# A fused attention and feed-forward stage: the feed-forward's first product on 64-column tiles, the turnings of x1 and x2 put side by side, the next chunk's projections moved forward in the slot

## The chip, the cores and the metric

The kernel runs on one core of a Trainium2 chip. The metric is the device time of one execution in microseconds, the median of several runs. TensorE (PE) multiplies, VectorE (DVE) and ScalarE (ACT) read the products from PSUM, GpSimd (POOL) does small work in SBUF, and SyncE (SP) issues transfers.

## The reference

Four residual stages follow each other over x of 64 batches x 64 steps x 256 columns, all in float32. The change touches the first; the others are an RNN scan, an LSTM scan and a convolution with a linear recurrence.

```python
# stage 0: attention to itself and to 4 condition tokens, a gate, a feed-forward
q, k, v = heads(z @ Wq + bq), heads(z @ Wk_is + bk_is), heads(z @ Wv_is + bv_is)   # 16 heads of 16
is_ctx = softmax(q @ k.T * scale + causal) @ v @ Wo_is + bo_is
cs_ctx = softmax(q @ k_cs.T * scale) @ v_cs @ Wo_cs + bo_cs
gate   = sigmoid([is_ctx, cs_ctx] @ Wgate + bgate)
x1     = ln(z + gate * cs_ctx + (1 - gate) * is_ctx)
x2     = ln(x1 + gelu(x1 @ W1 + b1) @ W2 + b2)      # W1 is 256 x 1024, W2 1024 x 256
x      = z + x2 @ Wout + bout
```

## The kernel before

The attention stage works on 8 chunks of 8 batches, and each chunk on 4 pairs of batches, so that a unit is 128 rows; there are 32 units. One slot handles five units at different steps: the scores of unit u, the projection of u-1, the feed-forward's first product of u-2, its second product of u-3 and the output projection of u-4. Each engine runs the slots in its own fixed program order, and semaphores join them, so the order of calls in `slot` on TensorE is the order of its work. The keys, queries and values of the next chunk are computed in the slots p == 2 and p == 3 of the current one. PSUM has 8 banks of 512 float32 columns: 0 and 1 hold scores and transposed probabilities, 2 the context, 3 the turned x1 or x2 and the output projection, 4 and 5 the projections and the next chunk's tiles, 6 and 7 the feed-forward. Four of the 36 slots only close what is open.

Of the kernel before, what the change touches and what calls it, by code (L numbers as in the profile page):

```python
# [15 lines left out]
ALU = mybir.AluOpType  # L16
ACT = mybir.ActivationFunctionType
# [4 lines left out]
P = 128  # L22
# [18 lines left out]
def cond_resid_kernel(nc, a, out):  # L41

    ctx = ExitStack()
    with ctx:
# [194 lines left out]
        def count(value):  # L239

            return max(value, 0) if isinstance(value, int) else value
# [149 lines left out]
        def before(t, end):  # L391
            return not isinstance(t, int) or t < end
# [590 lines left out]
        def opens(c):  # L983
            return not isinstance(c, int) or c < NCH
# [94 lines left out]
        def _(pe):  # L1079
# [85 lines left out]
            def query_tile(n, g, bank):  # L1165
                if since(n, 1):
                    pe.wait_ge(abias_done, PAIRS * n - 1)
                for k in range(KT):
                    x = mm(psum[:, bank + g, :], wq[:, k, g * P:(g + 1) * P], zT[:, k, :], start=k == 0, stop=k == 1)  # L1169
                x.then_inc(kq_ps, 1)  # L1170

            def value_tile(n, i):
                if i == 1:
                    pe.wait_ge(abias_done, PAIRS * n)
                elif since(n, 1):
                    pe.wait_ge(qt_done, KT * n + 1)
                else:
                    pe.wait_ge(vw_done[0], 2)
                for b in range(2):
                    for k in range(KT):  # L1180
                        x = mm(psum[:, 4 + i, b * D:(b + 1) * D], zT[:, k, (2 * i + b) * P:(2 * i + b + 1) * P],  # L1181
                               wv[:, k, :], start=k == 0, stop=k == 1)
                x.then_inc(v_ps, 1)
# [83 lines left out]
                x = mm(psum[:, 5, 0:D], cs_pT, vw[:, i, D:2 * D], start=False, stop=True)  # L1267
                x.then_inc(a_ps, 1)

            def turn(rows, turned):  # L1270
                for k in range(KT):
                    x = pe.transpose(psum[:, 3, k * P:(k + 1) * P], rows[:, k * P:(k + 1) * P], ident)  # L1272
                x.then_inc(turned, 1)

            def turn_x1(q, i):
                u = PAIRS * q + i
                pe.wait_ge(xh1, u + 1)
                pe.wait_ge(x2t_done, count(KT * (u - 1)))
                turn(ln1, x1t_ps)

            def turn_x2(q, i):
                u = PAIRS * q + i
                pe.wait_ge(xh2, u + 1)
                pe.wait_ge(xout_done, KT * u)
                turn(ln2, x2t_ps)

            def ff_up(q, i):
                u = PAIRS * q + i
                pe.wait_ge(x1t_done, KT * (u + 1))
                pe.wait_ge(y_done, u)  # L1290
                if isinstance(u, int) and u == 0:
                    pe.wait_ge(ld_w, LD_W)
                if isinstance(u, int) and u == 0:
                    pe.wait_ge(vw_done[1], 4)
                    pe.wait_ge(row_done, 2)
                if i == 3 and before(q, NCH - 2):
                    pe.wait_ge(vw_done[1], 2 * (q + 3))
                for half in range(2):
                    for j in range(4):
                        f = 4 * half + j  # L1300
                        for k in range(KT):
                            x = mm(psum[:, 6 + half, j * P:(j + 1) * P], w1[:, k, f * P:(f + 1) * P], x1T[:, k, :],  # L1302
                                   start=k == 0, stop=k == 1)
                    x.then_inc(ff_ps, 1)

            def ff_down(q, i):
# [17 lines left out]
            def slot(c, p):  # L1324
                projected, fed, summed, closed = (back(c, p, lag) for lag in (1, 2, 3, 4))
                last = not before(c, NCH - 1)
                if opens(c):
                    scores(c, p)
                if first_slot(c, p, 0):
                    gate_constants()  # L1330
                    fold_values(0)
                    value_tile(0, 0)
                    bias_rows()
                if summed:
                    ff_down(*summed)
                if fed:
                    turn_x1(*fed)
                if projected:
                    project(*projected)
                if closed:  # L1340
                    out_proj(*closed)
                if opens(c):
                    transposes(c, p)
                    if p == 0:
                        value_tile(c, 1)
                    if p == 1 and not last:
                        fold_values(c + 1)
                    if p == 2 and not last:
                        key_tile(c + 1, 0)
                    if p == 3 and not last:  # L1350
                        query_tile(c + 1, 0, 4)
                        query_tile(c + 1, 1, 4)
                    pv(c, p)
                if fed:
                    ff_up(*fed)
                if not opens(c) and p == 2:
                    pe.wait_ge(pt0_done, UNITS)
                    pe.wait_ge(pt1_done, UNITS)
                    pe.wait_ge(ctx_done, UNITS)
                    pe.wait_ge(gelu_done, FT * UNITS)  # L1360
                    mark_banks(pe, 0, 1, 2, 7)
                if summed:
                    turn_x2(*summed)
                if not opens(c) and p == 2:
                    pe.wait_ge(y_done, UNITS)
                    mark_banks(pe, 6)
                if opens(c):
                    if p == 2 and not last:
                        key_tile(c + 1, 1)
                    if p == 3 and not last:  # L1370
                        value_tile(c + 1, 0)

            pe.wait_ge(thin_done, 1)
            for bank in range(3):
# [3 lines left out]
                key_tile(0, g)  # L1378
            pe.wait_ge(ld_first, LD_FIRST)
            for g in range(KT):  # L1380
                query_tile(0, g, 6)
            pe.wait_ge(ld_cond, LD_COND)
            condition()
            gate_products()
# [13 lines left out]
        def _(dve):  # L1398
# [43 lines left out]
                for r in range(2):  # L1442
                    dve.tensor_copy(vw_stage[:, r, :], psum[:, 4 + r, :]).then_inc(vw_done[0], 1)

            def queries(n, bank):
                dve.wait_ge(scores_ps, PAIRS * n)
                for g in range(KT):
                    dve.wait_ge(kq_ps, 4 * n + 3 + g)
                    ts(qT[:, g, :], psum[:, bank + g, :], col("bq", g), None, ALU.add).then_inc(qt_done, 1)

            def values(n):
                dve.wait_ge(pv_ps, PAIRS * n)
# [99 lines left out]
            def slot(c, p):  # L1552
# [26 lines left out]
                if opens(c):  # L1579
                    if p == 0:  # L1580
                        values(c)
                    if p == 3 and not last:
                        queries(c + 1, 4)
                if projected:
                    normalise(0, ln1, *projected, rstd1, xh1)

# [2 lines left out]
            dve.memset(v_bd, 0.0).then_inc(half_done, 1)  # L1589
            dve.wait_ge(half_done, 2)  # L1590
            dve.wait_ge(ld_first, LD_FIRST)
            queries(0, 6)
            setup()
            gate_weights()
            slots(dve, slot)
# [4 lines left out]
        def _(act):  # L1600
# [52 lines left out]
            def copy_x1(q, i):  # L1653
                u = PAIRS * q + i
                act.wait_ge(x1t_ps, u + 1)
                act.wait_ge(ff_ps, 2 * u)
                for k in range(KT):
                    ac(x1T[:, k, :], psum[:, 3, k * P:(k + 1) * P], ACT.Identity, bias=col("ln1_b", k),
                       scale=col("ln1_g", k)).then_inc(x1t_done, 1)

            def copy_x2(q, i):
                u = PAIRS * q + i
                act.wait_ge(x2t_ps, u + 1)
                act.wait_ge(wout_ps, u)
                for k in range(KT):
                    ac(x2T[:, k, :], psum[:, 3, k * P:(k + 1) * P], ACT.Identity, bias=col("ln2_b", k),
                       scale=col("ln2_g", k)).then_inc(x2t_done, 1)
# [9 lines left out]
                       bias=cols[:, c0:c0 + 1]).then_inc(gelu_done, 1)  # L1677

            def slot(c, p):
                projected, fed, summed = (back(c, p, lag) for lag in (1, 2, 3))  # L1680
                last = not before(c, NCH - 1)
                if opens(c):
                    exps(c, p)
                if first_slot(c, p, 0):
                    fold_copy(0)
                    values(0)
                if fed:
                    copy_x1(*fed)
                if projected:
                    gate(*projected)  # L1690
                if opens(c):
                    copies(c, p)
                    if p == 1 and not last:
                        fold_copy(c + 1)
                    if p == 2 and not last:
                        key_tile(c + 1, 0)
                    copy_context(c, p)
                if fed:
                    gelu(*fed)
                if summed:  # L1700
                    copy_x2(*summed)
                if opens(c):
                    if p == 2 and not last:
                        key_tile(c + 1, 1)
                    if p == 3 and not last:
                        values(c + 1)

            act.wait_ge(half_done, 2)
            act.wait_ge(ld_first, LD_FIRST)
# [131 lines left out]
```

## Time and profile before

| what | value |
|---|---|
| time, median of 3 (lowest to highest) | 978.91 us (978.51 to 981.56) |
| profiled execution, its own time | 981.5 us |
| its span | 979.5 us |
| mean granted TensorE clock | 0.985 of full |
| TensorE matmul busy | 936.4 us, 96% |
| TensorE weight load busy | 801.6 us, 82% |
| VectorE busy | 553.5 us, 57% |
| ScalarE busy | 493.0 us, 50% |
| GpSimd busy | 207.4 us, 21% |
| line 470, the scans' product, share of the chain that ended last | 30% |
| lines 1302 and 1311, the feed-forward's two products, shares of that chain | 12% and 10% |

In a row of the timeline the two numbers are the start and the length in microseconds, then come the engine, the line, the operation, its tiles and how many instructions the row gathers. A matmul in float32 is carried out as two instructions, each with its own weight load (LDWEIGHTS), so that the 16 products of `ff_up` are 32 instructions; a transpose is one. Matmuls overlap their neighbours, and the end of a row is modelled; the starts of successive rows tell better what a group takes. "128*64 128x64" is a weight tile of 128 rows and 64 columns and a result of 128 x 64.

### The profile page before, as it was taken

The page shows a single profiled execution, that of the slowest core. Times are in us where ns is not written, and L with a number is a line of the kernel's source. Part 1 is how long each engine was busy: PE and PEld are TensorE (multiplying, and loading weights), DVE is VectorE, ACT ScalarE, POOL GpSimd, SP SyncE. Part 2 cuts the span into 40 slices and gives each one's busy share as a digit, 9 for nine tenths or more (in the row PEclk, how much of TensorE's full clock was granted, in tenths as well). Part 3 has the DMA queues.
Part 4 walks back from the last instruction along what each step waited for, and adds up shares of the span by engine and source line. Part 5 has one row for each costly group of instructions (what it writes and reads, how often), then busy time and mean ns, then how long its engine had stood idle before and what let it go on. Part 6 is the DMA issues. An engine that isn't in the chain of part 4 may idle for free.

```text
span 979.5 us, 33969 instructions
## 1 busy us (share of the span) xinstructions
PE 936.4 (96%) x13716; PEld 801.6 (82%) x13716; DVE 553.5 (57%) x1330; ACT 493.0 (50%) x1206; POOL 207.4 (21%) x329
## 2 busy tenths in 40 slices
PE   9779999999999999999999898999999999999797
PEld 6657878878788878778878777999999999999554
DVE  2665766856766766766766743234344343443655
ACT  1235565565655655646556453444444444443563
POOL 2022222221322222232231222111111111111410
PEclk9879999999999999999999999999999999999998
DMA  9621222221321322122221032112221100000005
GB/s 302 178 66 23 66 66 44 74 65 37 103 46 44 86 43 85 44 43 86 51 56 44 1 87 63 30 42 46 47 43 39 38 13 15 15 14 19 9 1 171
DMA packets 73308, 57.36 MB, mean 59 GB/s; under 512 B 42656, under 2 KB 57888, under 8 KB 73248
## 3 DMA queue, kind: packets, MB, share of 16 engines
q1 hardware_dynamic: 73248, 56.52, 22.2%
q8 instruction: 43, 0.70, 0.3%
q14 instruction: 17, 0.14, 0.0%
HBM read 35.39 MB, written 12.71 MB: 49 GB/s over the span
## 4 chain that ended last, share of the span: by engine, by line
PE 82%; DVE 6%; ACT 3%; issue 3%; POOL 0%; ACTq 0%; DVEq 0%; POOLq 0%
PE psum L470 30%; PE psum L1302 12%; PE psum L1311 10%; PE psum L1162 3%; PE psum L1207 3%; PE psum L1169 2%; PE psum L1181 2%; PE psum L1221 2%; PE psum L1320 2%; PE psum L1263 2%; PE psum L1266 2%; PE psum L1239 2%; PE psum L1272 1%; PE psum L1267 1%; PE psum L1264 1%
## 5 line engine op out<-in xcount | busy, mean ns | idle before, releaser
L470 PEld LDWEIGHTS psum<-arena 128*64 128x64 f32 x7744 | 290.6, 137 | 3.4 <-issue 1.9
L470 PE MATMUL psum<-arena 128*64 128x64 f32 (+1 forms) x7744 | 291.6, 238 | 1.7 <-issue 1.6
L1302 PE MATMUL psum<-arena 128*128 128x128 f32 x1024 | 122.5, 278 | 2.4 <-ACT arena L1646 1.8
L1302 PEld LDWEIGHTS psum<-arena 128*128 128x128 f32 x1024 | 116.7, 192 | 5.6 <-issue 3.4
L1311 PE MATMUL psum<-arena 128*128 128x256 f32 x512 | 118.9, 385 | 0.6 <-ACT arena L1676 0.6
L1311 PEld LDWEIGHTS psum<-arena 128*128 128x128 f32 x512 | 94.6, 190 | 13.6 <-ACT arena L1676 0.8
L1465 DVE TENSOR_REDUCE arena<-psum 128x16 f32<-128x1024 f32 x32 | 39.2, 1224 | 116.0 <-PE psum L1213 116.0
L1676 ACT ACTIVATE arena<-psum,arena 128x128 f32<-128x128 f32 x256 | 71.9, 372 | 26.7 <-PE psum L1302 26.6
L1747 POOL TENSOR_TENSOR arena<-arena 128x256 f32<-128x256 f32 x32 | 23.3, 729 | 287.1 <-DVE arena L1501 287.1
L802 ACT ACTIVATE arena<-psum 128x256 f32<-128x256 f32 x64 | 24.6, 385 | 100.4 <-PE psum L470 100.4
L653 DVE TENSOR_TENSOR arena<-arena 128x128 f32<-128x128 f32 x64 | 18.7, 292 | 86.8 <-ACT arena L802 86.8
L1620 ACT ACTIVATE arena<-arena 128x1024 f32<-128x1024 f32 x32 | 33.8, 1057 | 64.5 <-DVE arena L1472 64.5
L1651 ACT ACTIVATE arena<-arena 128x256 f32<-128x256 f32 x32 | 13.4, 417 | 96.7 <-DVE arena L1501 96.7
L1479 DVE TENSOR_REDUCE arena<-arena 128x16 f32<-128x1024 f32 x32 | 39.0, 1219 | 30.8 <-ACT arena L1620 30.8
L1764 POOL TENSOR_TENSOR arena<-arena 128x1 f32<-128x1 f32 x64 | 38.3, 598 | 76.2 <-DVE arena L1534 76.1
L927 POOL COPY arena<-arena 128x128 f32 (+1 forms) x64 | 27.0, 422 | 114.7 <-DVE arena L681 114.7
L921 POOL COPY arena<-arena 128x256 f32 (+1 forms) x32 | 20.3, 636 | 141.2 <-DVE arena L666 136.8
L1676 ACT ACT_TABLE_LOAD x30 | 38.5, 1283 | 16.6 <-PE psum L1302 16.2
L819 ACT ACTIVATE psum<-arena 128x512 f32<-128x512 f32 (+1 forms) x96 | 45.0, 511 | 0.1
L1221 PE MATMUL psum<-arena 128*128 128x128 f32 x256 | 35.1, 283 | 6.9 <-DVE arena L1485 6.9
L1485 DVE TENSOR_TENSOR arena<-arena 128x1024 f32<-128x1024 f32 x32 | 39.2, 1225 | 1.1
L1239 PEld LDWEIGHTS psum<-arena 128*32 128x32 f32 x1024 | 16.3, 110 | 28.7 <-issue 28.7
(158 smaller groups left out, 1575.4 us busy)
## 6 DMA issues: line engine op xcount, KB each, us to landing
arena<-in_xT SPq DMA_DIRECT2D x16, 512.0 KB, 4.4
vw_dram<-arena SPq DMA_DIRECT2D x32, 256.0 KB, 4.0
arena<-vw_dram SPq DMA_DIRECT2D x64, 128.0 KB, 2.7
arena<-arena SPq DMA_DIRECT2D x64, 64.0 KB, 2.4
arena<-in_x_nat SPq DMA_DIRECT2D x8, 512.0 KB, 4.2
arena<-arena SPq DMA_DIRECT2D x128, 32.0 KB, 2.9
arena<-taps_dram SPq DMA_DIRECT2D x16, 256.0 KB, 3.6
out<-arena SPq DMA_DIRECT2D x16, 256.0 KB, 2.2
```

Source lines behind the costliest of these rows:

```text
L470: x = mm(psum[COLS * c:COLS * c + COLS, bank, at:at + n], w[:, COLS * c:COLS * c + COLS], src, start=False, stop=stop, skip_group_check=True)
L819: return ac(psum[:, bank, 0:n * P].rearrange("p (g b) -> p g b", b=P), rows.unsqueeze(2).broadcast_to([P, n, P]), ACT.Copy)
L1221: pe.transpose(pT_ps[:, i, :], e[:, i * P:(i + 1) * P], ident)
L1239: x = mm(ctx_ps[32 * j:32 * j + 32, g, half * 64:half * 64 + 64], v_bd[:, 2 * p + half, 4 * g + j].rearrange("p h e -> p (h e)"), pT[:, 4 ...
L1302: x = mm(psum[:, 6 + half, j * P:(j + 1) * P], w1[:, k, f * P:(f + 1) * P], x1T[:, k, :], start=k == 0, stop=k == 1)
L1311: x = mm(psum[:, 6, 0:D], hT[:, k, :], w2[:, k, :], start=k == 0, stop=k == FT - 1)
L1465: dve.tensor_reduce(nmax, s3, AX.X, ALU.max).then_inc(nmax_done, 1)
L1479: dve.tensor_reduce(rsum, e3, AX.X, ALU.add).then_inc(rsum_done, 1)
L1485: tt(e3, e3, rinv.unsqueeze(2).broadcast_to([P, H, T]), ALU.mult).then_inc(p_done, 1)
L1620: ac(e, e, ACT.Exp, scale=SCALE).then_inc(exp_done, 1)
L1676: ac(hT[:, f, :], psum[:, 6 + f // 4, f % 4 * P:(f % 4 + 1) * P], ACT.Gelu, bias=cols[:, c0:c0 + 1]).then_inc(gelu_done, 1)
L1764: tt(rstd[:, w:w + 1], ve[:, w:w + 1], neg_half, ALU.pow).then_inc(scaled, 1)
```

## The change

`ff_up` computes each block of 128 result rows as two matmuls of 64 columns of weights, which write partitions 0 to 63 and 64 to 127 of the same bank. On TensorE `turn_x2` goes from the end of a slot to the next slot, behind `ff_down` and ahead of `turn_x1`; x1 is turned into columns 256 to 511 of bank 3, x2 into columns 0 to 255. The second key tile, and the first value tile, go ahead of `pv` in their slots; the second query tile takes the bank that the first value tile used, and waits until ScalarE has copied the values out. So a slot's last work is `pv` and `ff_up`. On ScalarE the copy of x2 moves in the same way, and the copy of the values goes ahead of the copy of the context.

```diff
             def query_tile(n, g, bank):
                 if since(n, 1):
                     pe.wait_ge(abias_done, PAIRS * n - 1)
+                    if g == 1:
+                        pe.wait_ge(v0_done, 4 * (n + 1))
                 for k in range(KT):
-                    x = mm(psum[:, bank + g, :], wq[:, k, g * P:(g + 1) * P], zT[:, k, :], start=k == 0, stop=k == 1)
+                    x = mm(psum[:, bank, :], wq[:, k, g * P:(g + 1) * P], zT[:, k, :], start=k == 0, stop=k == 1)
...
             def turn_x1(q, i):
                 u = PAIRS * q + i
                 pe.wait_ge(xh1, u + 1)
-                pe.wait_ge(x2t_done, count(KT * (u - 1)))
-                turn(ln1, x1t_ps)
+                pe.wait_ge(xout_done, count(KT * (u - 2)))
+                turn(ln1, D, x1t_ps)
...
                 for half in range(2):
+                    if i == 3 and before(q, NCH - 2):
+                        pe.wait_ge(vw_done[1], 2 * (q + 3) - 1 + half)
                     for j in range(4):
                         f = 4 * half + j
                         for k in range(KT):
-                            x = mm(psum[:, 6 + half, j * P:(j + 1) * P], w1[:, k, f * P:(f + 1) * P], x1T[:, k, :],
-                                   start=k == 0, stop=k == 1)
+                            for h in range(2):
+                                x = mm(psum[64 * h:64 * h + 64, 6 + half, j * P:(j + 1) * P],
+                                       w1[:, k, f * P + 64 * h:f * P + 64 * h + 64], x1T[:, k, :],
+                                       start=k == 0, stop=k == 1)
...
                 if summed:
                     ff_down(*summed)
+                if closed:
+                    turn_x2(*closed)
                 if fed:
                     turn_x1(*fed)
...
                     if p == 2 and not last:
                         key_tile(c + 1, 0)
+                        key_tile(c + 1, 1)
                     if p == 3 and not last:
-                        query_tile(c + 1, 0, 4)
+                        value_tile(c + 1, 0)
+                        query_tile(c + 1, 0, 5)
                         query_tile(c + 1, 1, 4)
                     pv(c, p)
...
-                if summed:
-                    turn_x2(*summed)
...
-                if opens(c):
-                    if p == 2 and not last:
-                        key_tile(c + 1, 1)
-                    if p == 3 and not last:
-                        value_tile(c + 1, 0)
...
             def copy_x2(q, i):
                 u = PAIRS * q + i
                 act.wait_ge(x2t_ps, u + 1)
+                act.wait_ge(x1t_ps, min(u + 3, UNITS) if isinstance(u, int) else u + 3)
...
+                if closed:
+                    copy_x2(*closed)
                 if fed:
                     copy_x1(*fed)
...
+                    if p == 3 and not last:
+                        values(c + 1)
                     copy_context(c, p)
                 if fed:
                     gelu(*fed)
-                if summed:
-                    copy_x2(*summed)
...
-                    if p == 3 and not last:
-                        values(c + 1)
```

## Rows read from the trace of the kernel before

**Rows 1.** Waits in front of TensorE, 240 to 500 us: total us, times, longest.

```profile
PE psum L1239 <- DVE arena L1494: 1.9, 4, 0.5
PE psum L1302 <- ACT arena L1646: 1.4, 4, 0.4
```

**Rows 2.** Timeline, parts of two slots in the middle of the attention stage.

```profile
299.92 3.84 PE L1302 MATMUL psum<-arena 128*128 128x128 f32 x32
...
303.59 0.38 PE L1272 MATMUL psum<-arena 128*128 128x128 f32 x2
...
303.81 1.89 PE L1181 MATMUL psum<-arena 128*128 128x256 f32 x8
...
313.56 1.05 PE L1320 MATMUL psum<-arena 128*128 128x128 f32 x8
...
314.45 1.04 PE L1221 MATMUL psum<-arena 128*128 128x128 f32 x8
...
338.03 0.38 PE L1272 MATMUL psum<-arena 128*128 128x128 f32 x2
...
338.34 0.41 PE L1200 MATMUL psum<-mask_r,mask_l 64*64 64x512 bf16 x4
```

**Rows 3.** Page, costliest groups: line 470; busy us, mean ns of one, idle before.

```profile
L470 PE MATMUL psum<-arena 128*64 128x64 f32 (+1 forms) x7744 | 291.6, 238 | 1.7 <-issue 1.6
```

More of the change, by code:

```diff
@@ L1175, in value_tile @@
                 elif since(n, 1):
-                    pe.wait_ge(qt_done, KT * n + 1)
+                    pe.wait_ge(abias_done, PAIRS * n - 1)
                 else:
@@ L1268, in project, with turn @@
                 x.then_inc(a_ps, 1)
-            def turn(rows, turned):
+            def turn(rows, at, turned):
                 for k in range(KT):
-                    x = pe.transpose(psum[:, 3, k * P:(k + 1) * P], rows[:, k * P:(k + 1) * P], ident)
+                    x = pe.transpose(psum[:, 3, at + k * P:at + (k + 1) * P], rows[:, k * P:(k + 1) * P], ident)
                 x.then_inc(turned, 1)
@@ L1284, in turn_x2 @@
                 pe.wait_ge(xout_done, KT * u)
-                turn(ln2, x2t_ps)
+                turn(ln2, 0, x2t_ps)
             def ff_up(q, i):
@@ L1295, in ff_up @@
                     pe.wait_ge(row_done, 2)
-                if i == 3 and before(q, NCH - 2):
-                    pe.wait_ge(vw_done[1], 2 * (q + 3))
                 for half in range(2):
+                    if i == 3 and before(q, NCH - 2):
+                        pe.wait_ge(vw_done[1], 2 * (q + 3) - 1 + half)
                     for j in range(4):
@@ L1380, in _ @@
             for g in range(KT):
-                query_tile(0, g, 6)
+                query_tile(0, g, 6 + g)
             pe.wait_ge(ld_cond, LD_COND)
@@ L1443, in fold_copy, with queries @@
                     dve.tensor_copy(vw_stage[:, r, :], psum[:, 4 + r, :]).then_inc(vw_done[0], 1)
-            def queries(n, bank):
+            def queries(n, banks):
                 dve.wait_ge(scores_ps, PAIRS * n)
@@ L1448, in queries @@
                     dve.wait_ge(kq_ps, 4 * n + 3 + g)
-                    ts(qT[:, g, :], psum[:, bank + g, :], col("bq", g), None, ALU.add).then_inc(qt_done, 1)
+                    ts(qT[:, g, :], psum[:, banks[g], :], col("bq", g), None, ALU.add).then_inc(qt_done, 1)
             def values(n):
@@ L1582, in slot @@
                     if p == 3 and not last:
-                        queries(c + 1, 4)
+                        queries(c + 1, (5, 4))
                 if projected:
@@ L1591, in _ @@
             dve.wait_ge(ld_first, LD_FIRST)
-            queries(0, 6)
+            queries(0, (6, 7))
             setup()
@@ L1657, in copy_x1 @@
                 for k in range(KT):
-                    ac(x1T[:, k, :], psum[:, 3, k * P:(k + 1) * P], ACT.Identity, bias=col("ln1_b", k),
+                    ac(x1T[:, k, :], psum[:, 3, D + k * P:D + (k + 1) * P], ACT.Identity, bias=col("ln1_b", k),
                        scale=col("ln1_g", k)).then_inc(x1t_done, 1)
@@ L1679, in slot @@
             def slot(c, p):
-                projected, fed, summed = (back(c, p, lag) for lag in (1, 2, 3))
+                projected, fed, closed = (back(c, p, lag) for lag in (1, 2, 4))
                 last = not before(c, NCH - 1)
```

## The prediction

> Where the change acts, in the 36 slots of the attention stage, the kernel is bound by TensorE's throughput: its busy share is near whole, and between 240 and 500 us the only waits listed in front of it are some for VectorE's copy of the transposed probabilities and a few for ScalarE's copies of the folded values out of banks 6 and 7 [rows 1]. So most of the gain must come from what the same multiplications cost on the array.
>
> The feed-forward's 32 instructions run from 299.92 to 303.59, 3.67 us. The output projection has the same shape, full width on both sides, and takes 0.89 us for 8, 111 ns each; 32 of those are 3.56 us. So about 0.11 us is spent where the array goes over from the 32-column tiles of the context product to the full width [rows 2]. Likewise the two transposes before the scores take 0.31 us until the scores start and only 0.22 us where full-width work follows (303.59 to 303.81): 0.09 us for going back to tiles [rows 2]. With the feed-forward on 64-column tiles between context product and scores, both changes of layout lose their place, if a pair of half-width matmuls runs side by side as fast as one of full width: 0.20 us a slot, over 32 slots 6.4 us. The turning of x2 moves ahead of the probabilities' transposes, which gives VectorE 0.2 us more of the 0.5 us that the context product waits once a chunk, and the first half of the feed-forward now waits only for the first of ScalarE's two copies, which frees the 0.35 us a chunk: over 7 chunks and 6 chunks 3.5 us [rows 1]. Against it stands a new wait of the second query tile for ScalarE's copies of the values, about 0.2 us in 7 chunks, 1.4 us. Sum: 978.9 - 6.4 - 3.5 + 1.4 = 970.4 us.
>
> The strongest way to the other side: a pair of half-width matmuls is slower than one of full width. In the recurrence the 128x64 form takes 37.7 ns for 64 rows, 75 ns a pair, where 111 ns for 128 rows would give 55 ns [rows 3]; if those 20 ns come on top of each of 32 pairs, the slot grows by 0.64 us less 0.20 us, and the kernel ends near 978.9 + 32 x 0.44 - 2.1 = 991 us.
>
> I take this for the less likely, because a half-width weight load and its matmul fit together into those 37.7 ns [rows 3], so the loads of a pair can hide behind 111 ns of streaming. Since one of the two changes of layout may stay, from 32 to 64 columns, I predict 971.0 us, 8 in 10 between 963 and 983. Chances: faster by over 0.3% 0.62, within 0.3% 0.19, slower by over 0.3% 0.19.

## The result, and the profile after

The changed kernel takes 1008.18 us (median of 4 runs, 1006.81 to 1009.71), the kernel before 978.92 us: ratio 1.0292, 95% interval 1.0273 to 1.0311. The prediction was 971.0 us. The page of the changed kernel, its head, the rows of the feed-forward's two products, L1315 the second and L1305 the first, and of line 470 (which answers to [rows 3]; busy us, mean ns of one, idle before):

```profile
span 1005.0 us, 36049 instructions
...
PE 948.6 (94%) x14740; PEld 805.9 (80%) x14740; DVE 554.9 (55%) x1330; ACT 493.6 (49%) x1206; POOL 207.9 (21%) x329
...
PEclk9989999998998997998999999999999999999998
...
q8 instruction: 83, 1.36, 0.6%
...
L470 PE MATMUL psum<-arena 128*64 128x64 f32 (+1 forms) x7744 | 292.9, 238 | 1.7 <-issue 1.6
L1315 PE MATMUL psum<-arena 128*128 128x256 f32 x512 | 125.1, 400 | 0.8 <-ACT arena L1678 0.8
L1305 PE MATMUL psum<-arena 128*64 128x128 f32 x2048 | 118.9, 274 | 0.6 <-DVE arena L1524 0.6
```

The same rows on the page of the kernel before, where the two products are L1302 and L1311:

```profile
PEclk9879999999999999999999999999999999999998
...
q8 instruction: 43, 0.70, 0.3%
...
L1302 PE MATMUL psum<-arena 128*128 128x128 f32 x1024 | 122.5, 278 | 2.4 <-ACT arena L1646 1.8
...
L1311 PE MATMUL psum<-arena 128*128 128x256 f32 x512 | 118.9, 385 | 0.6 <-ACT arena L1676 0.6
```

The scans' first product, in the kernel before and in the changed one:

```profile
613.62 2.45 PE L470 MATMUL psum<-arena 128*64 128x128 f32 x48 [1.55 <-issue]
...
638.70 3.76 PE L470 MATMUL psum<-arena 128*64 128x128 f32 x48 [1.56 <-issue]
```

Four things are to be seen. Line 470 is where it was, so the loss lies in front of the scans: their first product starts at 638.70 us, before at 613.62, and this 25.1 us is nearly all of the 25.5 us by which the span grew. (The medians lie 29.3 us apart: the profiled execution of before was the slowest of its runs, 981.56 us, and that of the changed kernel the fastest, 1006.81 us.) The product that was changed, L1305, is not busier than L1302 was (118.9 against 122.5 us), but L1315, which the diff leaves alone, went from 118.9 to 125.1 us. The clock row has dips in the middle of the stage that before lacks. And the queue that brings instructions moved 83 packets of 16 KB, before 43.

The same part of the timeline as in [rows 2], in a lap of the loop away from its ends:

```profile
325.35 1.05 PE L1324 MATMUL psum<-arena 128*128 128x128 f32 x8
326.24 1.04 PE L1223 MATMUL psum<-arena 128*128 128x128 f32 x8
...
329.04 0.65 PE L1241 MATMUL psum<-arena 128*32 128x64 f32 x32
329.63 3.71 PE L1305 MATMUL psum<-arena 128*64 128x128 f32 x64
333.27 0.41 PE L1202 MATMUL psum<-mask_r,mask_l 64*64 64x512 bf16 x4
```

The 64 half-width instructions go from 329.63 to 333.27, 3.64 us where 32 of full width took 3.67. Nothing is slower here. What is new shows in the waits in front of TensorE from 40 to 640 us (total, times, longest), answering to [rows 1]:

```profile
PE psum L1202 <- issue: 14.8, 4, 3.8
...
PE psum L1241 <- DVE arena L1495: 5.6, 9, 1.2
...
PE psum L1209 <- issue: 1.7, 2, 1.4
```

L1202 is the first product of a slot's scores. It waits four times, for nothing that the profile names. The middle chunks c = 2 to 6 are a loop in every engine's program, five laps with four jumps back, and all four waits stand at a jump. One of them in TensorE's timeline, then the same microseconds by windows (busy us and count of each engine, granted clock, DMA share, GB/s):

```profile
305.32 3.71 PE L1305 MATMUL psum<-arena 128*64 128x128 f32 x64
312.64 0.41 PE L1202 MATMUL psum<-mask_r,mask_l 64*64 64x512 bf16 x4 [3.61 <-issue]
312.86 1.02 PE L1209 MATMUL psum<-arena 64*64 64x256 f32 x10
315.31 1.13 PE L1209 MATMUL psum<-arena 64*64 64x256 f32 x6 [1.43 <-issue]
316.37 0.64 PE L1215 MATMUL psum<-arena 128*64 128x32 f32 x8
316.94 5.54 PE L1315 MATMUL psum<-arena 128*128 128x256 f32 x16
322.32 0.60 PE L1274 MATMUL psum<-arena 128*128 128x128 f32 x4
```

```profile
core 0: us, PE busy (x) PEld busy (x) DVE busy (x) ACT busy (x) POOL busy (x), PEclk, DMA share, GB/s
...
309.00:312.60 3.60, 0.04 (x2) 0.00 (x0) 0.00 (x0) 2.43 (x5) 0.00 (x0) 1.00 0.00 0
312.60:315.40 2.80, 1.32 (x17) 0.72 (x20) 0.00 (x0) 0.00 (x0) 0.00 (x0) 0.72 0.02 6
315.40:318.00 2.60, 2.60 (x17) 1.60 (x18) 0.94 (x1) 0.00 (x0) 0.00 (x0) 0.50 0.00 0
318.00:320.00 2.00, 2.00 (x6) 1.65 (x5) 1.68 (x4) 0.42 (x1) 0.00 (x0) 0.50 0.03 8
320.00:322.00 2.00, 2.00 (x9) 1.67 (x9) 1.33 (x3) 0.78 (x2) 0.00 (x0) 0.83 0.00 0
322.00:324.00 2.00, 2.00 (x13) 1.77 (x12) 1.79 (x5) 1.04 (x3) 0.00 (x0) 1.00 0.00 0
```

For comparison, a slot of the same kernel without a jump in front of it:

```profile
366.87 0.41 PE L1202 MATMUL psum<-mask_r,mask_l 64*64 64x512 bf16 x4
...
368.43 3.72 PE L1315 MATMUL psum<-arena 128*128 128x256 f32 x16
371.98 0.60 PE L1274 MATMUL psum<-arena 128*128 128x128 f32 x4
```

The jump shown costs in three ways. The array idles for 3.61 us. After ten instructions of L1209 it idles for another 1.43 us, in the midst of products that wait for no semaphore. And after those pauses the granted clock is 0.50 (1.2 instead of 2.4 GHz) until about 321 us, so that the second product of the feed-forward, 16 instructions, takes 5.38 us from its start to the next row instead of 3.55. From the scores' start to L1274 it is 9.68 us here, 5.11 us in the slot at 366.87, a loss of 4.57 us, with the first wait 8.2 us. The other three jumps are alike in the first wait, 3.55 to 3.80 us, and differ behind it: the granted clock is 0.50 from their first scores on, and only one of them has another wait listed, of 0.25 us.

The starts of the scores at p == 0 give the laps:

| kernel | five laps, us | sum |
|---|---|---|
| before | 70.26, 70.25, 70.24, 70.24, 70.25 | 351.24 |
| changed | 73.01, 76.66, 77.83, 78.02, 72.57 | 378.09 |

### The profile page after: what moved, and what is told of

Read it like the earlier page. It is cut to its first block and busy times, and to the rows that moved or that the text cites. A ratio compares the mean times of both kernels' runs of the same rounds, so it can differ in the third digit from the quotient of the medians.

```text
span 1005.0 us, 36049 instructions
## 1 busy us (share of the span) xinstructions
PE 948.6 (94%) x14740; PEld 805.9 (80%) x14740; DVE 554.9 (55%) x1330; ACT 493.6 (49%) x1206; POOL 207.9 (21%) x329
## 5 line engine op out<-in xcount | busy, mean ns | idle before, releaser
L470 PEld LDWEIGHTS psum<-arena 128*64 128x64 f32 x7744 | 291.9, 138 | 3.4 <-issue 1.9
L1315 PE MATMUL psum<-arena 128*128 128x256 f32 x512 | 125.1, 400 | 0.8 <-ACT arena L1678 0.8
L1305 PE MATMUL psum<-arena 128*64 128x128 f32 x2048 | 118.9, 274 | 0.6 <-DVE arena L1524 0.6
L1305 PEld LDWEIGHTS psum<-arena 128*64 128x64 f32 x2048 | 111.2, 137 | 3.9 <-ACT arena L1647 0.8
L1315 PEld LDWEIGHTS psum<-arena 128*128 128x128 f32 x512 | 99.0, 199 | 15.9 <-ACT arena L1678 1.1
L1678 ACT ACTIVATE arena<-psum,arena 128x128 f32<-128x128 f32 x256 | 72.1, 373 | 21.6 <-PE psum L1305 21.4
L1209 PE MATMUL psum<-arena 64*64 64x256 f32 x512 | 40.1, 404 | 1.8 <-issue 1.7
L1668 ACT ACTIVATE arena<-psum,arena 128x128 f32<-128x128 f32 x64 | 25.8, 454 | 28.5 <-PE psum L1274 28.5
```

Source lines behind the costliest of these rows:

```text
L470: x = mm(psum[COLS * c:COLS * c + COLS, bank, at:at + n], w[:, COLS * c:COLS * c + COLS], src, start=False, stop=stop, skip_group_check=True)
L1209: mm(s_ps[half * 64:half * 64 + 64, r, g * 256:(g + 1) * 256], qT[rows, g, b * T:(b + 1) * T], k_bd[rows, g, :, b * T:(b + 1) * T], start= ...
L1305: x = mm(psum[64 * h:64 * h + 64, 6 + half, j * P:(j + 1) * P], w1[:, k, f * P + 64 * h:f * P + 64 * h + 64], x1T[:, k, :], start=k == 0, ...
L1315: x = mm(psum[:, 6, 0:D], hT[:, k, :], w2[:, k, :], start=k == 0, stop=k == FT - 1)
L1678: ac(hT[:, f, :], psum[:, 6 + f // 4, f % 4 * P:(f % 4 + 1) * P], ACT.Gelu, bias=cols[:, c0:c0 + 1]).then_inc(gelu_done, 1)
```

## The experiments

**The loop on TensorE written out**, the other engines as in the changed kernel:

```diff
+            if unroll:
+                for c in range(2, NCH - 1):
+                    for p in range(PAIRS):
+                        slot(c, p)
+            else:
                 with eng.Fori(2, NCH - 1) as c:
...
-            slots(pe, slot)
+            slots(pe, slot, True)
```

Expected: 

> The changed kernel, with TensorE's five middle chunks written out one after the other instead of in a loop; the other engines keep their loops. Theory 1 (the loop's body is too long to be kept, so its instructions are fetched again at each of the four jumps back): no jump, so the 3.55 to 3.80 us waits in front of the mask products go, with the stall and the half clock behind them, about 7.8 us four times; time 973 to 979 us. Theory 2 (the wait at a chunk's start is for data or a semaphore, such as queries or the spread keys, that the new order brings late): the order and all waits are the same, so the waits stay and the time is near 1008 us. Theory 3 (half-width matmuls next to the tiled scores stall the array): stays as well, near 1008 us.

Measured: 980.06 us (10 runs), ratio to before 1.0008 (0.999 to 1.0027). Its page and two starts of a chunk in its timeline:

```profile
q8 instruction: 72, 1.18, 0.5%
```

```profile
232.85 0.41 PE L1207 MATMUL psum<-mask_r,mask_l 64*64 64x512 bf16 x4
...
302.40 0.41 PE L1207 MATMUL psum<-mask_r,mask_l 64*64 64x512 bf16 x4
```

A chunk takes 69.55 us and no wait stands in front of it; the five middle chunks take 347.74 us, 30.4 us less than in the changed kernel. The order, the waits on semaphores and the half-width products are all still there, so neither the order (theory 2) nor the half-width products by themselves (theory 3) make the loss: the jump is needed for it.

**The order alone**, the feed-forward at 128 columns:

```diff
-                            for h in range(2):
-                                x = mm(psum[64 * h:64 * h + 64, 6 + half, j * P:(j + 1) * P],
...
+                            x = mm(psum[:, 6 + half, j * P:(j + 1) * P], w1[:, k, f * P:(f + 1) * P], x1T[:, k, :],
+                                   start=k == 0, stop=k == 1)
```

Expected: 

> The changed kernel with the feed-forward's first product at 128 columns again: the new order of the slot alone, the loop in place. Theory 1: the loop's body on TensorE is back to before's 348 products and fits again: no waits at the jumps; the time is that of before with the gain of the order but without that of the tiles, 972 to 979 us. Theory 2: the order is the cause, so the waits stay: about 1008 us. Theory 3: no half-width products, no stall: as theory 1.

Measured: 978.99 us (10 runs), ratio 0.9998 (0.9984 to 1.0012), 43 packets of instructions as before, no wait at a jump. A chunk takes 69.88 us against 70.25. By slots (from the starts of successive scores) 16.19, 15.94, 17.90, 19.85 us, before 16.24, 16.49, 17.90, 19.63. The feed-forward's first product at full width, with the scores right behind it:

```profile
302.55 3.84 PE L1304 MATMUL psum<-arena 128*128 128x128 f32 x32
306.32 0.41 PE L1202 MATMUL psum<-mask_r,mask_l 64*64 64x512 bf16 x4
```

That is 3.77 us, 0.10 us more than the 3.67 us of before, where full-width transposes follow.

**The tiles alone**, in the order of before (the hunk of `ff_up` without the split wait):

Expected: 

> The kernel before with the feed-forward's first product on two 64-column tiles, the order of before. Theory 1: the body has 412 products as in the changed kernel, so each of the four jumps back costs 3.6 us of idle TensorE and some 4 us of stall and half clock behind: 1005 to 1012 us. Theory 2 (order): no waits, near 978. Theory 3 (half-width matmuls by themselves): the waits are there too, but only where tiles meet tiles, and here full-width turns of x2 lie between; no waits at the chunk's start, 975 to 990 us.

Measured: 1013.82 us in one run. The waits in front of TensorE from 150 to 640 us:

```profile
PE psum L1200 <- issue: 11.6, 4, 3.2
PE psum L1207 <- issue: 7.1, 4, 1.9
```

83 packets again, and the five laps take 380.8 us, before 351.2. So the tiles bring the loss, and it doesn't need the new order. Theory 3 expected no waits here, since full-width turns of x2 stand between the tiles and the scores.

**The kernel before, padded** with satisfied waits, four in front of each product:

```diff
                         for k in range(KT):
+                            for _ in range(4):
+                                pe.wait_ge(thin_done, 1)
                             x = mm(psum[:, 6 + half, j * P:(j + 1) * P], w1[:, k, f * P:(f + 1) * P], x1T[:, k, :],
```

Expected: 

> The kernel before, every product at full width and in the old order, with four waits on a semaphore that was reached long ago in front of each of the feed-forward's 16 products: 256 more instructions in TensorE's loop body, as many as the change adds as matmuls and weight loads, and no work for the array. Theory 1: waits of about 3.6 us appear at the four jumps back, 9 instead of 1 instruction packets come in a lap, and the time is 1005 to 1012 us, plus what the added waits cost where they stand. Theories 2 and 3: no wait at the jumps, the spacing of the laps stays at 70.25 us, and the time near 979 us but for what the added waits cost where they stand, the same in every slot.

Measured: 989.28 us in one run; laps of 71.21 and then 70.7 us, no wait at a jump, 45 packets. The page counts 34993 instructions, 1024 more than before over 32 units, 128 a lap: half of the dose, so the run doesn't speak against theory 1 and gives a lower bound for it.

**The padding doubled**, eight waits:

Expected: 

> The padded kernel with eight satisfied waits in front of each of the 16 products instead of four; the first padding came to only 128 instructions a lap, half of what the change adds, by the page's count. Theory 1, length of the body: the lap now has at least 256 instructions more than before, so waits of about 3 us appear at the four jumps back, with 8 or 9 instruction packets a lap, and about 7 us are lost at each; with what the waits cost where they stand, 1010 to 1030 us. If the 64-column products are needed for the stall, there is none at the jumps, no instruction packets in the middle laps, and all laps have one length, in all 985 to 1000 us.

Measured: 1097.93 us in one run, laps of 84.8 and then 84.3 us, since here the issuing of the waits sets the pace of the feed-forward, whose 32 instructions take over 7 us:

```profile
304.81 7.24 PE L1304 MATMUL psum<-arena 128*128 128x128 f32 x32 [0.42 <-ACT arena L1648]
```

But between 260 and 600 us, which takes in all four jumps, no packet comes, there are 47 in all, and no wait stands at the jumps, though the page's count is 36017, the same as with the tiles alone. Theory 1 failed in the form "256 instructions more are too many".

**Half of the tiles**: the changed kernel with the first half of the product at 128 columns, 128 array instructions a lap more than before instead of 256.

```diff
+                            n = P if half == 0 else 64
-                            for h in range(2):
+                            for h in range(P // n):
```

Expected: 

> The changed kernel with only the second half of the feed-forward's first product (bank 7, the half that stands next to the scores) on 64-column tiles, the first half at 128 columns: 32 products more than before in TensorE's loop body, 128 instructions, where the change has 64 and 256. The padded kernel had 1024 instructions more than before over its 32 units, so 128 a lap, and showed no waits at the jumps: by theory 1 in the form that a threshold lies between 128 and 256 more, this one has no waits either, a lap of 69.5 to 70.0 us and 974 to 980 us in all. If half-width products beside the scores are the cause by themselves, waits of 3.6 us appear at the jumps here too, and the time is about 1008 us.

Measured: 982.34 us (6 runs), ratio 1.003 (1.0008 to 1.0052), 45 packets, no wait at a jump. Half-width products next to the scores don't cause it. A lap is 70.33 us, above the 70.0 expected, and the timeline says why:

```profile
213.18 3.95 PE L1306 MATMUL psum<-arena 128*128 128x128 f32 x48
217.06 0.41 PE L1202 MATMUL psum<-mask_r,mask_l 64*64 64x512 bf16 x4
```

The product takes 3.88 us, 0.24 us more than with all of it in tiles and 0.11 us more than with all of it at full width in the same place: going over from full to half width inside it costs more than half of the product in tiles gains.

**Split along the rows**: the kernel before with twice the products, all 128 columns wide, so that code length and place are those of the tiles alone.

```diff
-                        for k in range(KT):
-                            x = mm(psum[:, 6 + half, j * P:(j + 1) * P], w1[:, k, f * P:(f + 1) * P], x1T[:, k, :],
...
+                        for h in range(2):
+                            for k in range(KT):
+                                x = mm(psum[:, 6 + half, j * P + 64 * h:j * P + 64 * h + 64],
+                                       w1[:, k, f * P:(f + 1) * P], x1T[:, k, 64 * h:64 * h + 64],
...
```

Expected: 

> The kernel before with each of the feed-forward's 16 products split along the moving rows, two products of 128 weight columns and 64 rows: the same number of array instructions as in the changed kernel (64 products a lap more) without any half-width tile. If the code's length and place count: the waits of about 3 us at the four jumps, some 83 packets, 28 to 35 us lost by them, besides what the split itself costs in every slot. If the half-width tiles are needed: no waits at the jumps, 47 packets, and laps of equal length.

Measured: 1114.76 us in one run, most of it from the split itself in every slot (laps of 84.4 us). The first scores of two of the laps, in the timeline, and the page's queue of instructions:

```profile
444.24 0.41 PE L1200 MATMUL psum<-mask_r,mask_l 64*64 64x512 bf16 x4 [2.01 <-issue]
...
534.20 0.41 PE L1200 MATMUL psum<-mask_r,mask_l 64*64 64x512 bf16 x4 [1.53 <-issue]
```

```profile
q8 instruction: 65, 1.06, 0.4%
```

Two of the four jumps refetch, without one half-width tile, and 65 packets are 47 and twice 9. So the tiles are not needed; but with this length and place the outcome changes from lap to lap.

**The body shifted**: the changed kernel with 24 small products at the start of the program.

```diff
+            for _ in range(24):
+                mm(psum[:, 0, 0:8], thin.broadcast_to([P, P]), thin.broadcast_to([P, 8]), start=True, stop=True)
             pe.wait_ge(ld_key, LD_KEY)
```

Expected: 

> The changed kernel with 24 more products of 8 columns at the very start of TensorE's program, long before the loop, in place of idle time there: 96 instructions of matmul and weight load that move the loop's body by 96 instructions against the 16 KB packets in which the code comes, and nothing else. Packets: the changed kernel took 83, the unrolled one 72, so a lap of the change is (72 - 83 + 4 x 9) / 4 = 6.25 packets long, and the second stall of a lap comes 28 array instructions behind the jump, which is taken for the first packet's end: the body begins near the end of a packet and lies in 8 packets. If what counts is how many packets the body touches, it now begins early in a packet, lies in 7, and the refetch is gone: laps of 69.5 us, 45 to 49 packets in all, 974 to 982 us. If the body's length alone counts, or the half-width products, all stays: 83 packets, waits of 3.6 us at the four jumps, 1008 us.

Measured: 986.37 us (5 runs), ratio 1.0063 (1.0041 to 1.0086). The page's queue and two starts of a chunk:

```profile
q8 instruction: 48, 0.79, 0.3%
```

```profile
174.49 0.41 PE L1202 MATMUL psum<-mask_r,mask_l 64*64 64x512 bf16 x4
...
243.88 0.41 PE L1202 MATMUL psum<-mask_r,mask_l 64*64 64x512 bf16 x4
...
313.28 0.41 PE L1202 MATMUL psum<-mask_r,mask_l 64*64 64x512 bf16 x4
```

Laps of 69.39 and 69.40 us, and no wait at a jump, with the loop and every instruction of it unchanged. The five laps take 346.97 us against 378.09: 31.1 us. The total missed its range because the 24 products didn't fit into idle time, as I had assumed: the first scores start at 34.14 us instead of 24.87, 9.3 us later; 986.4 less that is 977.1 us.

**Increments instead of waits**, six of an unused semaphore in front of each product, 384 instructions a lap by the text:

```diff
+                            for _ in range(6):
+                                apart(pe)
```

Expected: 

> The kernel before with six increments of an unused semaphore in front of each of the 16 products: no work for the array and at full width, at least 384 instructions a lap more by the program's text, more than the 256 of the change, so that even a body that was just short enough with the eightfold waits should now be too long. Length and place of the code: waits of about 3 us at the four jumps, over 80 packets, some 30 us lost by them, besides about 2 us a slot for the increments. If array instructions are needed: no waits at the jumps, some 49 packets, laps of equal length.

Measured: 1399.26 us in one run, laps of 122.7 to 123.3 us. 85 packets, and 43 of them between 243 and 858 us, in the five laps, as many as in the changed kernel's five; so all four jumps refetch, and array work isn't needed for it. The loss at the jumps did not come as expected:

```profile
367.15 0.41 PE L1200 MATMUL psum<-mask_r,mask_l 64*64 64x512 bf16 x4 [0.47 <-issue]
```

0.47 us is the longest of these waits, and the lap that ends without a jump back is as long as the others. Why the refetch is nearly free in this slow kernel the runs don't show.

## Why the prediction was wrong

**What made the kernel slower.** The half-width tiles double the instructions of one product, 128 matmuls and 128 weight loads more in each lap of TensorE's loop. With them the loop's beginning had to be fetched again when the program jumped back; the reading that fits best is that its code then lay across one 16 KB packet of instructions too many. In each of the laps behind a jump 9 packets came, and TensorE stood still at the four jumps, 14.8 us in all in front of the scores; some 6 to 9 us at half clock followed each, in one of them with a second stall of 1.43 us. With TensorE's loop written out the five middle chunks took 347.7 us instead of 378.1; with the loop kept and its code only moved by 96 instructions, 347.0 us. So moving the loop's code, with every instruction of it unchanged, took away the whole 31.1 us. That is the main cause, and it is more than the 29 us by which the kernel became slower.

How far the code reaches can be read off the packets: 83 for the changed kernel, of which four refetches are 36, and 72 with four more laps written out, so a lap is (72 - 83 + 36) / 4 = 6.25 packets. The second stall, 28 matmuls and weight loads behind the jump, fits the first packet's end. The body then begins near the end of a packet and touches eight; shifted by 96 instructions it begins early in one and touches seven. If one more is fetched ahead of the body's end, these are nine, the number that came in a lap, and eight. That is an estimate from the counts; no run shows which packets are held. Before, the body is one packet shorter, and none came between 230 and 516 us, over all four jumps. The Trainium skill, page "Runtime: NRT & Kernel Launch", section "Instruction fetch mechanics", gives TensorE 128 KiB of instruction memory, a FIFO refilled in blocks of 16 KiB with 256 instructions each. That is eight blocks, and the estimate fits: seven touched packets and one ahead were kept, eight and one ahead were not, though one kernel of the same length, told of below, kept them. The same section says that a taken branch out of "the current 2-page window" stalls for a fetch; the trace of before disagrees, as it jumps back over some five packets at four jumps and fetches none.

**The step that failed.** The prediction priced the tiles by what they cost on the array and gave the doubled instructions no price, arguing that the weight loads hide behind the streaming. They do hide: inside a lap the product is not slower, 3.64 us against 3.67. What it left out is that the code stands in a loop, how long that loop already was, and that a jump back has a price past some length. Neither the sum nor the named way to the other side has such a term.

**The named way to the slower side** was that a pair of half-width products would run 20 ns slower than one of full width, as the recurrence's do. It didn't happen: 64 half-width instructions take 3.64 us, 32 of full width took 3.67, and 3.77 with the scores right behind them as in the new order. The kernel did end on that side, but not by that road.

**The gain of the tiles was over-sized.** The prediction expected 0.20 us a slot from two changes of the array's layout that would lose their place. With the new order in all of them, a chunk takes 69.88 us at full width, 69.55 us with tiles and TensorE's loop written out, and 69.39 us with tiles and the loop's code shifted: 0.33 to 0.49 us for four slots, 0.08 to 0.12 us a slot, 2.6 to 3.9 us over 8 chunks in place of 6.4. That is about the 0.09 us in front of the scores. Of the 0.11 us between the context product on 32 columns and the feed-forward 0.08 us stayed (3.64 us against the 3.56 us that the prediction took as free of it), as the prediction allowed when it said that one of the two may stay. The Trainium skill, page "TensorEngine Tiling (Array Packing)", section "Tiling Modes", says that changing the tiling mode drains the engine; 64 columns are another mode than 32. The 0.08 us are in keeping with that, though the trace doesn't show what the array does in them.

**The order was about right in size in the middle chunks.** Expected were 3.5 us less for waits and 1.4 us more for the second query tile, 2.1 us less in all. With the order alone a chunk went from 70.25 to 69.88 us: the second slot of a chunk, where the context product and the feed-forward had waited, fell by 0.55 us, and the last, where the second query tile now waits for the values' copy, grew by 0.22 us, as predicted; its query tiles take 3.75 us where they took 3.53. That is 1.8 us over the five middle chunks. The ends of the stage give most of it back: the first chunk took 71.70 us against 70.77, and from the last scores to the scans' first product it was 50.0 us against 49.1. From the first scores to the scans' first product 0.4 us were left, 589.0 against 589.4, in one profiled execution of each, and the whole time did not change (978.99 us, ratio 0.9998, 0.9984 to 1.0012). Why the ends grew the runs don't show.

**Together**, with the refetch avoided, the change is worth 0.7 to 0.9 us a chunk. From the first scores to the first product of the scans the profiled executions took 589.4 us before, 585.3 with TensorE's loop written out and 585.1 with the body shifted. The whole time does not show these 4 us: with the loop written out the median is 980.06 us, ratio 1.0008 (0.999 to 1.0027). The runs of both kernels spread over 5 us and more, with mean granted clocks from 0.981 to 0.993 before and 0.982 to 0.988 written out. In the profiled executions nothing outside of the stage eats the gain: behind the scans' first product they took 365.9 us before and 365.1 us written out. But that of before, 981.56 us, was the slowest of its runs, and the other, 977.16 us, the fastest of its ten. So a gain of the whole kernel is not shown, and where the 4 us go in a usual execution stays open.

**What else stays open.** Three kernels in the order of before had 256 instructions a lap more than it at nominally the same place. With half-width tiles all four jumps refetched, with products split along their rows two of four, and with satisfied waits as padding none. So at the edge not only the number decides. That the padding takes less code than the page counts is ruled out: the program spells out 16 of the 32 units, so eight waits, counted as four instructions, should add 1024 instructions or four packets to the 43 of before, and four waits half of that; 47 and 45 came. Whether a fetch ahead races with the jump was not tested. In a kernel whose every product has six increments of a semaphore in front of it all four jumps refetched as well, but the longest wait at one was 0.47 us; why so little is open too.

## What to carry to other kernels

Before doubling the instructions of a product inside a loop, look how much code a lap has: compare the number of instruction packets with and without the change, and look for waits put down to "issue" at the loop's first instruction and for a dip of the granted clock behind them. If they are there, shorten the body, write the loop out, or shift where it begins. What shifts it has to be priced too: here 24 small products at the start, meant for idle time, moved everything behind them by 9.3 us. A stall on TensorE can cost more than itself: here one of 3.61 us cost 8.2 us, as a second stall and a granted clock of 0.50 stood behind it.

## What the runs showed of the hardware

- Code of about 6.25 packets a lap was fetched again at every jump or at none, by a shift of 96 instructions: 83 packets against 48, 378.1 against 347.0 us for five laps.
- 9 packets came in a lap behind a jump that refetched, more than the 6.25 of the body itself.
- A jump's 3.61 us idle, with 1.43 us more in the first slot, cost 8.2 us in all; from 315.4 to 320 us the granted clock was 0.50.
- With its second half alone at half width the feed-forward's first product took 3.88 us, against 3.64 us all in tiles and 3.77 us all at full width, each with the scores behind it; at full width with full-width transposes behind it, it took 3.67 us.
- Satisfied waits are not free: four in front of each of the feed-forward's 16 products made a lap 0.45 us longer, eight made the 16 products 7 us long, twice the 3.67 us of before.
